# Issuing the column rows and the repeated bias rows from ScalarE's DMA queue instead of SyncE's, in a four-layer graph network

### What does this kernel compute?

```python
x = _layernorm(x + L0(x, w_qkv, w_proj, b_proj, ln_gamma, ln_beta, adj))   # A: masked attention, 8 heads, inner norm
x = _layernorm(x + L1(x, adj, Wq, bq, Wk, bk, Wv, bv, Wo, bo))             # B: masked attention, 8 heads
x = _layernorm(x + L2(x, adj, weight, bias))                               # C: norm_adj @ (x @ weight) + bias
x = _layernorm(x + L3(x, adj, adj, b))                                     # D: A = adj @ x; C = A + b
                                                                           #    max over n of relu(A + (C - A))
# the end of L0:
#   o = o @ w_proj + b_proj
#   ln = (o - mean) * rsqrt(var + eps) * ln_gamma + ln_beta
#   return o + ln
```

### Which lines change?

The nine loads of the columns and the repeated rows are taken out of SyncE's program and put at the head of ScalarE's, ahead of its first cast. Sources, targets and semaphores are the same.

```diff
@@ -638,14 +638,8 @@
                 if n == 0:
                     sp.dma_start(adj[:], a["adj"]).then_inc(adj_loaded, 16)
             load_x(1)
-            for dst, src in column_loads:
-                sp.dma_start(dst, src).then_inc(const_loaded, 16)
-            for dst, name, of in row_loads[:3]:
-                sp.dma_start(dst[:], row(name)).then_inc(rows_loaded[of], 16)
             for src, dst, _, _, name, _ in weight_blocks[BLOCKS_A:]:
                 sp.dma_start(dst, src).then_inc(weights_loaded[name], 16)
-            for dst, name, of in row_loads[3:]:
-                sp.dma_start(dst[:], row(name)).then_inc(rows_loaded[of], 16)
 
             def step(u):
                 if is_unit(u, "A") and units[u][1] + 2 < pairs:
@@ -666,6 +660,11 @@
 
         @block.scalar
         def _(act):
+            for dst, src in column_loads:
+                act.dma_start(dst, src).then_inc(const_loaded, 16)
+            for dst, name, of in row_loads:
+                act.dma_start(dst[:], row(name)).then_inc(rows_loaded[of], 16)
+
             def split_weights(first, end):
 
                 for _, staged, hi, _, name, loads in weight_blocks[first:end]:
```

### Where does the old version spend its time?

The page is one execution under the profiler, slowest core; times in us unless marked ns, Lnnn a source line. Parts: engine busy times, 40 slices in busy tenths (PEclk is TensorE's granted clock), DMA queues, the critical chain, the costliest instruction groups (busy, mean ns, idle before and its releaser), DMA issues.

```text
span 247.4 us, 6594 instructions; the slowest of 8 cores (241.1 to 247.4 us)
## 1 busy us (share of the span) xinstructions
PE 218.8 (88%) x2354; PEld 189.0 (76%) x2354; DVE 197.5 (80%) x510; ACT 201.8 (82%) x743; POOL 149.9 (61%) x159
## 2 busy tenths in 40 slices
PE   5895799999999999999999999999999999894730
PEld 2784488898887989898988899889988889773510
DVE  1661169998966797879899989988999969899985
ACT  3468379999899989998999899998999999762420
POOL 1007107474757375757487648764895396978673
PEclk9799599999999999999999999999999999997555
DMA  5896000110010001000100100010001000010022
GB/s 126 187 94 219 4 3 1 45 42 4 0 45 3 0 5 44 3 3 0 45 0 4 44 3 3 0 45 1 4 3 42 3 1 3 1 45 0 10 74 87
DMA packets 7726, 7.70 MB, mean 31 GB/s; under 512 B 519, under 2 KB 7694, under 8 KB 7694
## 3 DMA queue, kind: packets, MB, share of 16 engines
q1 hardware_dynamic: 7694, 7.28, 11.9%
HBM read 5.18 MB, written 2.10 MB: 29 GB/s over the span
## 4 chain that ended last, share of the span: by engine, by line
PE 27%; DVE 20%; ACT 19%; POOL 14%; issue 11%; DMA 6%; SPq 2%; POOLq 0%; DVEq 0%
ACT probs L711 11%; PE ring L355 6%; POOL probs L1326 5%; PE ring L405 5%; PE ring L430 5%; DMA b_last<-in_L_gnn_ln_beta 4%; PE scores L395 3%; ACT pT L725 3%; POOL rstd_I L1346 2%; PE ring L468 2%; PE ring L418 2%; DMA x_in_A<-in_x 2%; DVE stats_I L1020 2%; DVE pre_sum L1061 2%; DVE neg_max L988 1%
## 5 line engine op out<-in xcount | busy, mean ns | idle before, releaser
L1326 POOL TENSOR_TENSOR probs<-probs,inv_denom 128x512 f32<-128x512 f32 x64 | 65.7, 1049 | 58.5 <-DVE inv_denom L994 58.5
L711 ACT ACTIVATE probs<-scores,neg_max 128x128 f32<-128x128 f32 x256 | 93.4, 425 | 0.5 <-DVE neg_max L988 0.5
L711 ACT ACTIVATION_READ_ACCUMULATOR probs<-scores,neg_max 128x1 f32 x256 | 67.4, 263 | 0.0
L988 DVE TENSOR_REDUCE neg_max<-scores 128x4 f32<-128x512 f32 x64 | 40.9, 681 | 7.8 <-PE scores L395 7.8
L725 ACT COPY pT<-ring 128x512 f32<-128x512 f32 x64 | 37.3, 628 | 10.6 <-PE ring L405 10.3
L405 PE MATMUL ring<-ident,probs 128*128 128x128 f32 x256 | 36.5, 279 | 4.8 <-POOL probs L1326 4.4
L405 PEld LDWEIGHTS ring<-ident,probs 128*128 128x128 f32 x256 | 28.6, 142 | 10.6 <-issue 6.5
L395 PEld LDWEIGHTS scores<-kT,qT 32*128 32x128 f32 x512 | 17.6, 191 | 5.4 <-issue 5.2
L395 PE MATMUL scores<-kT,qT 32*128 32x128 f32 x512 | 21.3, 293 | 0.5 <-ACT kT L696 0.4
L418 PE MATMUL ring<-pT,v 128*32 128x128 f32 x512 | 18.7, 277 | 0.6 <-ACT pT L725 0.6
L981 DVE TENSOR_TENSOR xT_lo<-ring,xT_hi 128x512 fp32r<-128x512 f32 x16 | 10.9, 680 | 10.2 <-ACT xT_hi L677 10.2
(11 more groups left out here) (139 smaller groups left out, 622.6 us busy)
## 6 DMA issues: line engine op xcount, KB each, us to landing
x_in_A<-in_x SPq DMA_DIRECT2D x8, 256.0 KB, 2.7
out<-result SPq DMA_DIRECT2D x7, 256.0 KB, 2.1
stage_A<-in_L_gnn_w_qkv SPq DMA_DIRECT2D x3, 256.0 KB, 4.9
stage_A<-in_L_gnn_w_proj SPq DMA_DIRECT2D x1, 256.0 KB, 7.0
stage_B<-in_L_gnn_Wq SPq DMA_DIRECT2D x1, 256.0 KB, 10.8
stage_B<-in_L_gnn_Wk SPq DMA_DIRECT2D x1, 256.0 KB, 12.3
stage_B<-in_L_gnn_Wv SPq DMA_DIRECT2D x1, 256.0 KB, 13.0
stage_B<-in_L_gnn_Wo SPq DMA_DIRECT2D x1, 256.0 KB, 12.0
```

The source lines that it names most:

```text
L711: last = nc.scalar.activation(probs[s][:, b, h, :], scores[g][:, slot * P:(slot + 1) * P], ACT.Exp, bias=neg_max[s][:, g, slot:slot + 1], ...
L988: nc.vector.tensor_reduce(neg_max[u % 2][:, g, :], scores[g][:].rearrange("p (n k) -> p n k", k=P), AX_X, ALU.max, negate=True).then_inc(m ...
L1326: tt(probs_, probs_, by, ALU.mult).then_inc(probs_ready[b * FC + c], 1)
```

### How fast was the old version?

| | |
|---|---|
| median of 3 runs | 247.44 us (247.03 to 249.12) |
| the profiled execution's own time | 249.17 us |
| its span, slowest core (6) | 247.4 us |
| spans of the 8 cores | 241.1 to 247.4 us |
| busy on core 6 | PE 88%, ACT 82%, DVE 80%, POOL 61% |
| mean DMA rate over the span | 31 GB/s |

### What was predicted before the run?

It took TensorE, nearly always busy from 30 us on, to carry any opening shift to the end. Contention (+1 to +2.5 us) and the freed row wait (-0 to -2) summed to about +0.9 us: 248.3 us, range 244.8 to 251.6.

### What happened to the run time?

The edit cost 2.6% of the run time.

The changed kernel takes 253.57 us (median of 4 runs, 252.67 to 254.07). Against the kernel before on the same chips the ratio is 1.0258, with a 95% interval of 1.0218 to 1.0298: it is slower by about 6 us. The profiled execution took 253.27 us; the spans of its cores run from 244.1 to 251.5 us, with core 0 the slowest.

What follows compares the result with a forecast made beforehand.

Steps and rivals of the forecast that it cites:

- ScalarE would lose at most half a microsecond: Head of ScalarE: nine issues, some 3.2 us, mostly fit its 2.8 us idle before the first cast; cost at most 0.5 us.
- contention would cost 1 to 2.5 us: Opening: 0.64 MB of rows share DMA engines with first weights, delaying query and key weights and first scores; +1 to +2.5 us.
- its two terms: Opening: +1 to +2.5 us from shared DMA bandwidth and -0 to -2 us from the freed row wait, summed to about +0.9 us.
- a bad draw: Core 6's opening: 87 GB/s in 12 to 18 us against core 0's 202, taken as untypical; ordinary cores gain nearly nothing.
- up to 2 us come back on the worst core from earlier rows: Core 6's opening: early rows take resid_A off the third input's path; up to about 2.6 us back, summed as -0 to -2.
- a shift of the opening reaches the end: From 30 us on TensorE is busy 29.57 of 30 us, so a shift of the start reaches the end almost whole.

### Why was the prediction wrong?

The prediction gave 248.3 us with a range of 244.8 to 251.6, and the kernel takes 253.57 us, 2.6% more than before. The main cause is that a load that reads one 1 KB bias row 128 times is far slower than its bytes say, and slows the loads beside it. Put into a second queue from 2.2 us on, such loads delay the first weights and the second input in SyncE's queue, which the opening waits for. With only three of the five rows on ScalarE's queue, and its first cast as early as before, the kernel was still 1.9% slower. With the same three loads reading 128 different rows of a weight matrix (a kernel that computes other values, for this measurement only) the loss was gone, and the kernel was 1.0% faster than before. The DMA engines of a core moved 135 GB/s from 6 to 12 us in the first of these and 278 GB/s in the second.

**That ScalarE would lose at most half a microsecond: wrong.** Nine issues were costed at 3.2 us, to be put where ScalarE had 2.8 us of idle. Their durations on SyncE's queue had been 3.9 us in sum on core 6 already, as the two last took 0.87 and 0.68 us there. On ScalarE they took 5.7 to 9.3 us on the eight cores. The last two took 1.5 to 3.6 us each (but for one of 0.48), while SyncE's issues were long as well (on core 0 2.69 us for the second input, 0.47 before). The kernel before had shown such a wait, 4.24 us in SyncE's seventeenth issue on core 6: SyncE has nothing else to do then, and ScalarE has. On top, the 1.28 us table load had run in idle time and now ran behind the issues. The first cast came 4.0 us later in the mean (9.4 against 5.4). By itself this is the smaller part of the loss in the measured time: with ScalarE kept busy by copies until 9.8 us, and all loads as before, the kernel was 0.55% slower.

The Trainium skill, in *ScalarE: Activation LUTs*, section *What ACT_TABLE_LOAD costs*, gives about 1283 ns for the load, plus some 1380 ns of drain at a switch of tables. The trace agrees on the load (1.28 us); no drain shows behind this first one, where the cast starts 0.02 us after it.

**That contention would cost 1 to 2.5 us: the right term, mis-sized.** It priced 0.64 MB at 150 to 200 GB/s, with 1 to 3 us of it reaching the query and key weights. With three loads of distinct rows in the second queue that is about what was seen: the second input's cast came 0.8 us later than in the kernel before (15.6 against 14.9), and the key weight's cast waited 2.2 us for its load in the mean, against 0.8 before. With three loads of a repeated row the second input's cast came 4.4 us later (19.2), and the key weight's waited 4.9 us. The sum has small slips besides (1 to 3 us became +1 to +2.5, and the middles of its two terms add up to +0.75, not +0.9), which change nothing. The prediction had seen 87 GB/s at a DMA share of 0.99 from 12 to 18 us on core 6 and called it a bad draw; at that rate its 0.64 MB take 7 us, not 3 to 4. In that stretch two of the repeated rows were on their way: the second landed at 16.9 us, the third at 19.8. The prediction never asked what was being moved there. That this core's slow stretch had the same cause fits the runs with repeated and distinct rows, and was not tested by itself.

The Trainium skill, in *DMA: Bandwidth & Descriptors*, section *Queues, rings and completion order*, says that each DMA engine takes turns between the queues that have work, a packet at a time. The late landings agree with that: with three rows in the other queue the key weight's cast waited 3.3 to 7.4 us for its load (0.2 to 1.7 in the kernel before), though SyncE had issued it as early as before. The Trainium skill, in *DMA: Bandwidth & Descriptors*, section *Issuing engines are not separate DMA queues*, adds that a second issuing engine saves only the time of issuing; here even that was lost, as the issuing engine was the one with work to do.

**That up to 2 us come back on the worst core from earlier rows: wrong.** The first three rows were issued 3.3 us earlier, but in the mean GpSimd could add two of them only 0.6 us earlier (15.4 against 16.0), since both queues were slow together. The wait for the third input did go, but because everything in front of it was later. It had been worth more than its 2.5 us of idle: from the second input's cast to the end core 6 took 233.2 us before, and no core took more than 228.0 after. With the three loads of distinct rows the same add came at 12.0 us and the gain was real: the slowest core went to 244.2 us, against 246.7 before.

**That the two costs are simply there to be added up: not so.** Holding ScalarE alone, with all loads as before, moved the second input's cast by 4.5 us; three repeated rows in the second queue without a hold moved it by 4.4; in the changed kernel it was 5.4 us. Both delay the same casts of the first weights, and the longer one hides the other. In the measured time they are unequal, since that is of the slowest core. A hold is the same on every core and covers part of the worst core's wait for the third input (mean core 3.3 us later, slowest 1.3 us, ratio 1.0055). Late loads differ from core to core and make their own worst core (mean 3.5, slowest 4.3 us, ratio 1.0189). In the changed kernel core 0 is that core: the cast of its second input started 7.9 us late, TensorE had idled 3.04 us for that input, and the granted clock was 0.73 from 18 to 24 us and 0.70 from 24 to 30 us, part at the 1.2 and part at the 2.4 GHz level, against 1.00 in both on core 0 before.

**That a shift of the opening reaches the end: right.** From the second input's cast to the end of the span every core of the changed kernel took 226.5 to 228.0 us, for starts from 17.5 to 23.5 us.

What stays open: what in the DMA engines or in the memory makes the repeated read slow. The packets in ScalarE's queue took 1.3% of the 16 engines' span with three repeated rows and 0.7% with distinct ones, some 1.4 us, less than the 3.6 us by which the second input's cast was later. The comparison also changed the tensor, from a bias to a weight, along with the repetition; no run read one row of a weight 128 times. Issued by GpSimd the same nine loads cost little or nothing (0.9998, or 1.003 over all ten runs), but there the first row was also issued 1.8 us later and landed 2.6 us later, in half as many packets, so whether the queue, the moment or the packets saved it is not told apart; no run issued the rows from ScalarE at a later moment. The kernel with distinct sources still had two repeated rows, behind the weights on SyncE's queue. The size of the loss varies between sets of runs: a second set of the changed kernel gave 1.0143 (1.0026 to 1.0259), so that the 1.9% with three rows can't be set apart from the loss with all five.

### What carries over to other kernels?

Price a load by what the trace shows of that kind of load, not by its bytes: here rows repeated over 128 partitions did less harm behind the first weights, in the same queue. The first issues in SyncE's and ScalarE's queues took 0.24 to 0.55 us here, later ones up to 3.6 us on ScalarE and 4.2 us on SyncE. A compute engine that issues loads ahead of its first work can be stuck in them, and its first table load then ran behind them. Where the time is that of the slowest core, look at the spread of the cores as well as at their mean: the same 3.3 to 3.5 us on the mean core cost 1.3 or 4.3 us here.

### What was not expected of the hardware?

- Repeated against distinct rows, with the same 1 KB packets, bytes, queue and moment: 135 against 278 GB/s per core from 6 to 12 us, at a mean DMA share of 0.76 against 0.99. In the slow case the DMA engines were not even busy all the time.
- Two issuing engines are held up at one time: on core 0, ScalarE from 3.60 to 7.32 us and SyncE from 3.80 to 7.91 us, in issues whose like took about 0.45 us each earlier in the queue.
- The nine issues from GpSimd took 0.5 to 0.7 us each on core 0, none of them longer, while the five rows landed 7.7 to 11.3 us after their issue.
- The first table load and the issues overlap: with a copy ahead of the issues the load ran from 0.74 to 2.02 us and the first issue started at 1.18 us.
